# Output projection, layer norm, logits and choice of experts in one block

**Profile.** One profiled execution on the slowest core, in us unless ns is written; L12 is line 12 of the kernel. 1 busy time (PEld: TensorE's weight loads), 2 busy tenths in 40 slices (PEclk: granted clock), 3 DMA queues, 4 the chain that ended last, 5 costly groups with the idle time before them and its releaser, 6 DMA issues. The chain is left out here.

```text
span 943.6 us, 18079 instructions
## 1 busy us (share of the span) xinstructions
PE 844.0 (89%) x6604; PEld 706.2 (75%) x6604; DVE 550.2 (58%) x1300; ACT 476.6 (51%) x1057; POOL 261.6 (28%) x223
## 2 busy tenths in 40 slices
PE   6389999999994697899999999987569999999996
PEld 6379999999994475455554555356559999999996
DVE  6854465444640676878889887027854654446541
ACT  6234455444541342158778778745424554445540
POOL 0335334553313156000000000000243345533452
PEclk9999999999998686559999999887569999999999
DMA  9315443554413639702223000003714435544351
GB/s 317 135 50 140 124 106 82 128 138 124 79 21 61 196 95 238 137 18 53 53 53 98 8 3 2 2 1 92 264 43 135 108 82 123 139 124 107 80 145 53
DMA packets 60938, 93.34 MB, mean 99 GB/s; under 512 B 8475, under 2 KB 49435, under 8 KB 59912
## 3 DMA queue, kind: packets, MB, share of 16 engines
q1 hardware_dynamic: 45768, 71.12, 25.3%
q0 software_dynamic: 15120, 21.56, 13.6%
HBM read 69.27 MB, written 27.53 MB: 103 GB/s over the span
## 5 line engine op out<-in xcount | busy, mean ns | idle before, releaser
L1298 DVE TENSOR_REDUCE a_piecemax<-a_ring 128x1 f32<-128x512 f32 (+1 forms) x256 | 150.4, 647 | 19.1 <-PE a_ring L1269 9.9
L1519 ACT ACTIVATE a_probs<-bank 128x512 f32<-128x512 f32 (+1 forms) x256 | 128.7, 578 | 62.5 <-PE bank L1257 44.2
L1269 PE MATMUL a_ring<-kt,qt 50*128 50x512 f32 (+3 forms) x384 | 130.8, 459 | 5.8 <-DMA qt<-q_parts 5.1
L1432 PE MATMUL bank<-qt,kt 52*128 52x512 f32 (+1 forms) x256 | 104.1, 485 | 4.0 <-PEq L780 1.7
L712 DVE SCALAR_TENSOR_TENSOR hlo_a<-up_a,hhi_a 128x320 fp32r<-128x320 f32 x128 | 62.9, 491 | 75.8 <-ACT hhi_a L553 72.9
L712 DVE SCALAR_TENSOR_TENSOR hlo_b<-up_b,hhi_b 128x320 fp32r<-128x320 f32 x128 | 62.9, 491 | 75.0 <-ACT hhi_b L553 72.0
L327 POOL DMA_INDIRECT accumulated<-ysb_a,row_out_a x40 | 63.0, 1574 | 122.8 <-ACT ysb_a L561 115.2
L476 PE MATMUL down_a<-w2hi_a,hhi_a 128*128 128x256 f32 x320 | 92.3, 288 | 0.0
L476 PE MATMUL down_b<-w2hi_b,hhi_b 128*128 128x256 f32 x320 | 92.3, 288 | 0.0
L476 PE MATMUL down_a<-w2hi_a,hlo_a 128*128 128x256 f32 x320 | 90.7, 283 | 0.0
L476 PE MATMUL down_b<-w2hi_b,hlo_b 128*128 128x256 f32 x320 | 90.7, 283 | 0.0
(11 more groups left out here) (286 smaller groups left out, 2123.9 us busy)
## 6 DMA issues: line engine op xcount, KB each, us to landing
w1raw_a<-in_L_ffn_w SPq DMA_DIRECT2D x8, 1024.0 KB, 6.2
w2raw_a<-in_L_ffn_w SPq DMA_DIRECT2D x8, 1024.0 KB, 5.3
w1raw_b<-in_L_ffn_w SPq DMA_DIRECT2D x8, 1024.0 KB, 6.1
w2raw_b<-in_L_ffn_w SPq DMA_DIRECT2D x8, 1024.0 KB, 5.4
qt<-q_parts SPq DMA_DIRECT2D x16, 256.0 KB, 5.3
X<-in_L_attn_x SPq DMA_DIRECT2D x4, 512.0 KB, 5.8
normalised<-xn_a SPq DMA_DIRECT2D x4, 512.0 KB, 12.2
X<-accumulated SPq DMA_DIRECT2D x4, 512.0 KB, 6.0
```

Of the source, the lines that this page charges most:

```text
L1269: mm = pe.matmul(bank[:, at * w:(at + 1) * w], self.qt[lane:lane + MROWS, 2 * m + q, i * P:(i + 1) * P], self.kt[lane:lane + MROWS, m, k0: ...
L1298: dve.tensor_reduce(self.piecemax[:, par, p, i:i + 1, k0 // BANK], self.ring[use % len(self.ring)][:, 0:w], AX.X, ALU.max, negate=True).th ...
L1432: mm = pe.matmul(bank[:, 0:w], keys, qt[lane:lane + KROWS, 2 * n + p, q0:q0 + w], start=True, stop=True, skip_group_check=True)
L1519: act.activation(to[:, p, par, :], score[k % SCORES][:, 0:w], ACT.Exp).then_inc(expd, 1)
```

**Starting point.**

| what | value |
|---|---|
| time, median of 3 runs | 942.5 us (942.08 to 942.66) |
| the profiled execution: time, span | 945.69 us, 943.6 us |
| TensorE busy, share of span | 844.0 us, 89% |
| VectorE, ScalarE, GpSimd busy | 550.2, 476.6, 261.6 us |
| output projection: first rounding to last add of `X` | 626.8 to 647.3 us |
| its period for one tile, mid-loop | 1.06 us |
| norm, logits and choices of block "b" | 647.9 to 673.8 us |
| GpSimd's last product of the facts ends | 685.4 us |
| first product of an expert starts on TensorE | 697.1 us |
| granted TensorE clock 637 to 647.8, 660 to 697, 715 to 730 us | 1.00, 0.50, 1.00 |

**Computes.**

```python
x = x + 0.5 * ffn(layernorm(x), Wg, w1, w2)          # block "a"
x = x + attn(layernorm(x))                           # ends in out @ Wo
x = x + 0.5 * ffn(layernorm(x), Wg, w1, w2)          # block "b"

def ffn(x, Wg, w1, w2):                              # 8 experts, top 2, 640 rows each
    probs = softmax(x @ Wg)
    gate_vals, expert_idx = top_k(probs, 2)
    pos = rank of each choice within its expert      # kept while pos < 640
    dispatched = x[rows chosen by each expert]
    h = relu(dispatched @ w1[e]); y = h @ w2[e]
    return sum over the two choices of gate * y
```

**Change tried.**

`project_out` gets the layer norm, the scaling, the turns, the logits and the choice of experts of the block that follows. Its loop runs over tiles with lags: the statistics of a tile are taken two rounds after its projection, its scaling six, its turn seven and its logits nine rounds after. The choices of all four quarters follow behind VectorE's loop. The normalised rows are stored by this block, which waits for the stores. `ffn` "b" keeps only what follows the choice; it no longer loads constants, and its loads of weights and stores of `X` stay in it. The routing's constants and small arrays are allocated once for the program. `split_w1` of the first expert now stands ahead of the exponentials on ScalarE, and its rest behind the facts on VectorE. `choose_experts`, `measure` and `invert` are the former code as functions.

```diff
+        @block.sync
+        def _(sp):
+            for g in range(LNG):
+                sp.wait_ge(s_xn, LNT * (g + 1))
+                sp.dma_start(xn_dram.rearrange("(t p) d -> p t d", p=P)[:, g * LNT:(g + 1) * LNT, :],
+                             xn[:, g * LNT:(g + 1) * LNT, :]).then_inc(s_xnout, 16)
+            sp.wait_ge(s_xnout, 16 * LNG)
...
+            for t in range(TILES + GATE):            # TensorE; GATE = 9
+                if t + 1 < TILES:
+                    turn_tile(t + 1)
+                if 0 <= t - XTURN < TILES:           # XTURN = 7
+                    turn_scaled(t - XTURN)
+                if 0 <= t - GATE < TILES:
+                    gate_tile(t - GATE)
+                if t < TILES:
+                    multiply_tile(t)
...
+            for t in range(TILES + XCOPY):           # ScalarE; XCOPY = 8
+                if t < TILES:
+                    round_tile(t)
+                if t % LNT == 1 and 0 <= t // LNT - 1 < LNG:
+                    root(act, veps, sd, s_var, s_sd, normed, t // LNT - 1)
+                if 0 <= t - SCALE < TILES:           # SCALE = 6
+                    scale_row_tile(act, X, rstd, nmr, xn, s_nmr, s_xn, normed, t - SCALE)
+                if 0 <= t - XCOPY < TILES:
+                    copy_turned(t - XCOPY)
...
-            for t in range(TILES):                   # VectorE
-                dve.wait_ge(s_hi, t + 1)
-                dve.tensor_tensor(alo[:, t % 2, :, :], turn[t % 2][:, 0:D]...)
-                if t:
-                    add(t - 1)
-            add(TILES - 1)
-            dve.wait_ge(s_add, TILES)
+            for t in range(TILES + 2):
+                if t < TILES:
+                    rest_tile(t)
+                if 0 < t <= TILES:
+                    add(t - 1)
+                if 1 < t:
+                    dve.wait_ge(s_add, t - 1)
+                    step(dve.bn_stats(stats[:, t - 2, :], X[:, t - 2, :]), t % LNT == 1)
+                if 1 < t and t % LNT == 1:
+                    measure(dve, step, stats, mv, veps, nwt, s_var, normed, t // LNT - 1)
+                if 2 < t and t % LNT == 2:
+                    invert(dve, step, mv, sd, rstd, nwt, nmr, s_sd, s_nmr, normed, t // LNT - 1)
+            for q in range(LNG):
+                if q == 1:
+                    invert(dve, step, mv, sd, rstd, nwt, nmr, s_sd, s_nmr, normed, LNG - 1)
+                dve.wait_ge(s_gate, (q + 1) * LNT)
+                choose_experts(dve, step, route, gated[q % 2], q, s_copied)
...
+            else:                                    # ffn "b", ScalarE
+                for k in range(KD):
+                    split_w1(0, k)
             act.wait_ge(s_count, 4)
             act.activation(exps[:, :, :], shifted[:, :, :], ACT.Exp).then_inc(s_exp, 1)
...
+            if not first:                            # ffn "b", VectorE, behind the facts
+                for k in range(KD):
+                    rest_w1(0, k)
```

More of the change, by code:

```diff
@@ L41, with choose_experts, measure @@
 LNT = TILES // LNG
-def normalise(dve, step, X, stats, mv, veps, sd, rstd, nwt, nmr, s_var, s_sd, s_nmr, normed, g):
+@dataclass
+class Router:
+    identf: object
+    before: object
+    onesb: object
+    iota: object
+    restart: object
+    lane_iota: object
+    block_iota: object
+    lane: object
+    tile_base: object
+    spare: object
+    wg: object
+    logits: object
+    top: object
+    topi: object
+    expert: object
+    onehot: object
+    count: object
+def choose_experts(dve, step, route, bank, q, copied=None):
+    a, b = q * LNT, (q + 1) * LNT
+    logits, top, topi, expert, onehot = route.logits, route.top, route.topi, route.expert, route.onehot
+    step(dve.tensor_copy(logits[:, a:b, :], bank[:, a * EXPERTS:b * EXPERTS].rearrange("p (t e) -> p t e", e=EXPERTS)))
+    if copied is not None:
+        dve.sem_inc(copied, 1)
+    for t in range(a, b):
+        step(dve.max(top[:, t, :], logits[:, t, :]), t == b - 1)
+    for t in range(a, b):
+        step(dve.max_index(topi[:, t, :], top[:, t, :], logits[:, t, :]), t == b - 1)
+    step(dve.tensor_copy(expert[:, :, a:b], topi[:, a:b, 0:TOPK].rearrange("p t k -> p k t")))
+    for k in range(TOPK):
+        step(dve.tensor_tensor(onehot[:, k, a:b, :], route.iota[:, a:b, :],
+                               expert[:, k, a:b].rearrange("p (t o) -> p t o", o=1).to_broadcast(
+                                   [P, LNT, EXPERTS]), ALU.is_equal), k == TOPK - 1)
+    step(dve.tensor_tensor(route.count[:, :, a:b].rearrange("p e t -> p t e"), onehot[:, 0, a:b, :],
+                           onehot[:, 1, a:b, :], ALU.add))
+def normalise(dve, step, X, stats, mv, veps, sd, rstd, nwt, nmr, s_var, s_sd, s_nmr, normed, g):
+    for t in range(g * LNT, (g + 1) * LNT):
+        step(dve.bn_stats(stats[:, t, :], X[:, t, :]), t == (g + 1) * LNT - 1)
+    measure(dve, step, stats, mv, veps, nwt, s_var, normed, g)
+    invert(dve, step, mv, sd, rstd, nwt, nmr, s_sd, s_nmr, normed, g)
+def measure(dve, step, stats, mv, veps, nwt, s_var, normed, g):
     a, b = g * LNT, (g + 1) * LNT
-    for t in range(a, b):
-        step(dve.bn_stats(stats[:, t, :], X[:, t, :]), t == b - 1)
     for t in range(a, b):
@@ L53, in normalise, with invert @@
     step(dve.tensor_scalar(nwt[:, a:b], veps[:, a:b], -0.5, None, ALU.mult), False)
+def invert(dve, step, mv, sd, rstd, nwt, nmr, s_sd, s_nmr, normed, g):
+    a, b = g * LNT, (g + 1) * LNT
     dve.wait_ge(s_sd, normed + g + 1)
@@ L80, in scale_rows, with ffn @@
         scale_row_tile(act, X, rstd, nmr, xn, s_nmr, s_xn, normed, t)
-def ffn(nc, X, x_dram, Wg, w1, w2, xn_dram, acc, consts, out_dram, norm, tag):
+def ffn(nc, X, x_dram, Wg, w1, w2, xn_dram, acc, consts, route, out_dram, norm, tag):
     first = x_dram is not None
@@ L106, in ffn @@
         NX = 4
[L107 to L129, removed]
+        identf, before, onesb, wg = route.identf, route.before, route.onesb, route.wg
+        iota, restart, lane_iota, block_iota = route.iota, route.restart, route.lane_iota, route.block_iota
+        lane, tile_base, spare = route.lane, route.tile_base, route.spare
+        logits, top, expert, onehot, count = route.logits, route.top, route.expert, route.onehot, route.count
+        if first:
+            xn = sb("xn", [P, TILES, D], F32)
+            stats = sb("stats", [P, TILES, 6], F32)
+            mv = sb("mv", [P, TILES, 2], F32)
+            veps = sb("veps", [P, TILES], F32)
+            sd = sb("sd", [P, TILES], F32)
+            rstd = sb("rstd", [P, TILES], F32)
+            nwt = sb("nwt", [P, TILES], F32)
+            nmr = sb("nmr", [P, TILES], F32)
+            xt = sb("xt", [P, NX, D], F32)
         shifted = sb("shifted", [P, TILES, EXPERTS], F32)
@@ L135, in ffn @@
         gates = sb("gates", [P, TOPK, TILES], F32)
-        expert = sb("expert", [P, TOPK, TILES], F32)
-        onehot = sb("onehot", [P, TOPK, TILES, EXPERTS], F32)
-        count = sb("count", [P, EXPERTS, TILES], F32)
         countb = sb("countb", [P, ET], BF16)
@@ L180, in ffn @@
         lbank = [down[0], turn, learn, down[1]]
-        s_const = sem("s_const")
-        s_gates_in = sem("s_gates_in")
+        s_const, s_gates_in = (sem("s_const"), sem("s_gates_in")) if first else (None, None)
         s_x = [sem(f"s_x{g}") for g in range(LNG)] if first else None
@@ L186, in ffn @@
         s_vec, s_var, s_sd, s_nmr, steps = norm
-        normed = LNG * ("a", "p", "b").index(tag)
-        s_xn = sem("s_xn")
-        s_xnout = sem("s_xnout")
+        normed = 0
+        s_xn, s_xnout = (sem("s_xn"), sem("s_xnout")) if first else (None, None)
         s_passed = sem("passed")
-        s_rt = sem("s_rt")
-        s_xt = sem("s_xt")
-        s_gate = sem("s_gate")
+        s_rt, s_xt, s_gate = (sem("s_rt"), sem("s_xt"), sem("s_gate")) if first else (None, None, None)
         s_exp = sem("s_exp")
@@ L269, in _ @@
                 load_x(0)
-            sp.dma_start(identf[:, :], consts["identf"]).then_inc(s_gates_in, 16)
-            sp.dma_start(wg[:, :, :], Wg.rearrange("(k p) e -> p k e", p=P)).then_inc(s_gates_in, 16)
-            if first:
+                sp.dma_start(identf[:, :], consts["identf"]).then_inc(s_gates_in, 16)
+                sp.dma_start(wg[:, :, :], Wg.rearrange("(k p) e -> p k e", p=P)).then_inc(s_gates_in, 16)
                 for g in range(1, LNG):
                     load_x(g)
-            for dst, src in ((before[:, :], consts["before"]), (onesb[:, :], consts["onesb"]),
+            for dst, src in () if not first else ((before[:, :], consts["before"]), (onesb[:, :], consts["onesb"]),
                              (iota[:, :, :], consts["iota"]), (restart[:, :], consts["restart"]),
@@ L289, in _ @@
                 sp.dma_start(tokens(acc[TOKENS:TOKENS + CAP, :]), X[:, 0:ROWTILES, :]).then_inc(s_acc, 16)
-            for g in range(LNG):
+            for g in range(LNG if first else 0):
                 sp.wait_ge(s_xn, LNT * (g + 1))
@@ L337, in _ @@
```

(140 more changed lines are left out.)

**Forecast.** The serial stretch to the count, about 26 us, and the projection's loop bound the path: loop ends near 661 us, next block starts near 672.3, 1.4 earlier; after late weights 0.5 to 1.5 us remain, giving 941.2 us, range 937.5 to 944.8.

**After the run.** Run time went up by 0.69%.

The changed kernel takes 946.44 us (median of 20 executions, 939.56 to 953.91), the kernel before 938.42 us (20 executions, 935.43 to 946.7) measured beside it. The two medians are 8.0 us apart; by the fast executions alone, which leave out the slowest one of the changed kernel's 20, the ratio is 1.0069 with a 95% interval of 1.0046 to 1.0092: slower by 6.5 us, between 4.3 and 8.6. The profiled execution took 948.55 us, with a span of 946.7 us; TensorE is busy for 840.5 us of it (89%), VectorE for 549.8, ScalarE for 475.7 and GpSimd for 261.4, each within 4 us of the kernel before.

What follows compares the result with a forecast made beforehand.

Steps and rivals of the forecast that it cites:

- The mutual waits: Projection loop, from the sixth tile: VectorE and ScalarE wait for each other twice in four tiles; 9 us instead of 4.3.
- The stretch behind the loop: Loop end near 661 us to next block near 672.3: choice 1.95, inverse 1.0, scalings about 4.5, last choice 1.95.
- Four scalings with turns and gates: Behind the projection loop, between the last inverse and the last choice: four scalings with turns and gates, about 4.5 us.
- The late weights: Start of the next block: first weights are now fetched there, 12.7 us to the facts against 11.6 before.
- The strongest way to slower: Loop's mutual waits cost 11 us for four tiles, late weights add 1 to 2 us, giving 945 us; slower 0.19.

**Why the prediction was wrong.**

The forecast was 941.2 us, slightly faster or no change, in a range of 937.5 to 944.8; measured was 946.44 beside 938.42 us for the kernel before, slower by 0.69% (0.46 to 0.92%). It was wrong in its range and in its likelier direction. It had been worked out from the 942.5 us of three early executions of the kernel before, so that as a difference it was 1.3 us less, where 6.5 us more were measured. The steps that failed are the price of the scalings, turns and logits that stay behind the loop, 4.5 us in the forecast and 7.65 in the trace, and the rest of the first expert's weights on VectorE, which the sum did not hold and which cost 1.6 us.

The main cause is that the fused loop hands back all that the fusion hides. Norm, logits and choices were a serial stretch of 26.5 us; in the changed kernel 13.65 us of it are left behind the loop, but the loop itself went from 20.5 to 36.0 us (34.0 in a second trace of the same kernel, 37.9 in one with a change behind the loop only). About 6.5 us of that are mutual waits of VectorE and ScalarE: ScalarE waits for the variances, then for the inverse, and the rounding that VectorE needs for its next tile stands behind them. With the square root, scaling, turn, copy and logits one round later and nothing else changed, VectorE's waits for the rounding fell from 6.8 to 1.2 us, the loop to 27.4 us, and the kernel took 934.11 us, ratio 0.9968 (0.9924 to 1.0013). It is not TensorE's clock: from the sixth tile to the end of the loop, at a granted clock of 1.00 both times, the changed kernel took 25.8 us in its second trace and the one with the longer lags 19.3. Products put into TensorE's waits, which left VectorE's waits as they were, changed nothing (ratio 1.0068). Of the other 9 us by which the loop grew, about 2 go with the falls of the clock in the first trace. The other 7 are there without the mutual waits too: VectorE is then busy for 22.6 us of the loop, against 13.5 in the kernel before, and 1.3 of the 7 are statistics behind the last add.

Point by point:

- **The mutual waits** were foreseen, at 9 us for four tiles. Measured were 8.2 and 10.5 us (rest of the seventh tile at 634.50, of the eleventh at 642.70, of the fifteenth at 653.20). The loop was to end 34.2 us after the first rounding; it took 36.0, and 34.0 in the trace with the higher clock. The mechanism held, and its size within the spread of the clock.
- **The stretch behind the loop** is the term of the sum that was mis-sized. "Four scalings with turns and gates (about 4.5)" took 7.65 us: from the first scaling at 663.55 to the last quarter's logits at 671.20. At a granted clock of 0.50 TensorE took 1.17 us for each turn with the logits of an earlier tile, and the logits lag the turn by two tiles, so that three tiles' logits (2.57 us) remain when the last tile is turned; this is read from the trace, no run changed it. The whole tail came to 13.65 us where 11.3 were forecast. The terms that the forecast names for it add up to 9.4 only, so 1.9 us of its 11.3 had no name and hid part of the miss; between the last choice and the count the trace has 0.55. The next block then started 49.7 us after the first rounding, where the forecast had 45.5 and the kernel before 47.0: not 1.5 us earlier (1.4 in the forecast's words) but 2.7 later (0.6 later in the second trace of the changed kernel).
- **The late weights** were priced at 12.7 us from the start of the block to the facts, 1.1 over the path that ended this before. By the traces ScalarE's facts ended 10.4 us after the count, ahead of GpSimd's (11.5). TensorE's products of the facts waited for ScalarE's, and the sums that VectorE takes from them came 12.7 us after the count, against 12.25 before: 0.4 us more. The load itself took 4.9 us, not the 7.0 that had been read from the kernel before, in a stretch with a mean DMA share of 0.84.
- **The rest of w1 on VectorE was left out of the sum.** This is what the rounding of the first expert's weights (w1) leaves over. It was moved behind the facts, ahead of the rest of the first gathered rows. The turn of the second pair of rows goes into a bank that waits for the first pair's rest, so the turn, which had waited for the gather before, now waited 3.6 us for VectorE. Count to first product became 25.5 us instead of 23.3. With the rest of w1 put between the rests of the first and second pair of rows it was 23.9 us.

The strongest way to slower had been named as longer mutual waits (11 us for four tiles) with 1 to 2 us from the late weights, ending at 945 us. That 946.44 is near to it is luck: 945 stood 2.5 us above the kernel before as it was then known, the measured time 6.5 above. The waits were near the forecast's 9 us and the late weights cost 0.4; the tail and the order on VectorE made up the difference.

What stays open: from the first rounding on, two traces of the changed kernel are 3.3 and 5.7 us longer than the one trace of the kernel before, against 6.5 us (4.3 to 8.6) by the repeated times. The trace of the kernel before was itself a long execution (945.69 us). The clock of whole executions hardly accounts for the 6.5 us: its mean was 0.924 over the changed kernel's 20 and 0.925 over the 38 of the kernel before that were run beside the experiments. What the attention ahead adds, whose length differs by up to 9.7 us between traces, was not separated. That the longer lags and the moved rest of w1 together beat the kernel before is seen only in one trace of each (311.8 against 316.8 us from the first rounding to the end); whole times do not show it (ratio 0.9993, 0.9951 to 1.0034).

**What to carry to other kernels.**

When a serial stage is folded into a loop, what is hidden is only what fits into gaps: write down for each engine the order of its instructions in one round, and look for a wait on a neighbour that stands ahead of an instruction which the same neighbour needs next; one round more of lag removes it without any work saved. Price what stays behind the loop at the granted clock of that stretch, by the lags it has to drain. And when a piece of work is moved on one engine, follow who waits for the work behind which, or ahead of which, it now stands.

**What was not expected of the hardware.**

The granted TensorE clock differs from execution to execution of one kernel, and the time goes with it: of the changed kernel's 20 executions the fastest (939.56 us) had a mean clock of 0.931 and one of 952.49 us had 0.921, with a correlation of -0.93 over all of them. In the loop alone it was 0.77, 0.86 and 0.92 in three traces with the same loop, which took 37.9, 36.0 and 34.0 us. In the first trace of the changed kernel it fell to 0.50 (1.2 GHz) twice there, from 647 to 650 us, after TensorE had stood for most of 644 to 646, and from 657 us on, after it had stood through 655 to 656; it stayed at 0.50 until the products of the first expert were under way, at about 704 us. The Trainium skill, "TensorE: Matmul & The Clock Gate", Part 1, calls the throttled state the default, which activity releases; the traces agree with 0.50 after waits and 1.00 (2.4 GHz) again in the products.

Whether filling TensorE's waits would have kept the clock up where it fell is not shown. With eight unread products in each of six rounds and 31.0 us busy the loop's mean clock was 0.91, and 0.92 in the second trace without them and 25.6 us busy; in both it was at 1.00 from the sixth tile to the end of the loop, and low only ahead of that.
